# Three edge sums of a graph network: waits by units of 16 tiles, and 15 padding tiles of a layer left out

**Profile.** The page is one execution under the profiler, slowest core; times in us unless marked ns, Lnnn a source line. Parts: engine busy times, 40 slices in busy tenths (PEclk is TensorE's granted clock), DMA queues, the critical chain, the costliest instruction groups (busy, mean ns, idle before and its releaser), DMA issues. The chain is left out here.

```text
span 18894.8 us, 198531 instructions
## 1 busy us (share of the span) xinstructions
PE 7735.9 (41%) x33299; PEld 6930.8 (37%) x33300; DVE 3706.3 (20%) x4254; ACT 2904.5 (15%) x13762; POOL 13516.1 (72%) x14217
## 2 busy tenths in 40 slices
PE   5443155434434334334335333434434434334333
PEld 2332144433334334334334333433433334334333
DVE  3225711111111111111112111111111111111113
ACT  2000111111111111111111111111111111111111
POOL 3772777777777777777773777777777777777774
PEclk8556555555555555555556555555555555555555
DMA  3212100000000000000002100000000000000001
GB/s 103 53 53 92 13 7 7 7 7 7 7 7 7 7 7 7 7 7 7 7 7 62 11 7 7 7 7 7 7 7 7 7 7 7 7 7 7 7 7 10
DMA packets 659321, 296.35 MB, mean 16 GB/s; under 512 B 351575, under 2 KB 628332, under 8 KB 657922
## 3 DMA queue, kind: packets, MB, share of 16 engines
q0 software_dynamic: 455680, 168.10, 8.2%
q1 hardware_dynamic: 202813, 124.51, 2.6%
q10 hardware_dynamic: 406, 0.09, 0.0%
HBM read 207.97 MB, written 87.17 MB: 16 GB/s over the span
## 5 line engine op out<-in xcount | busy, mean ns | idle before, releaser
L110 POOL DMA_INDIRECT l_rows<-table,l_idx x13312 | 12644.5, 950 | 4621.5 <-issue 4056.3
L1058 PE MATMUL l_ps<-l_rows,l_hot 128*128 x28160 | 6320.2, 375 | 146.5 <-issue 0.2
L1058 PEld LDWEIGHTS l_ps<-l_rows,l_hot 128*128 128x128 f32 x28160 | 6139.5, 330 | 471.2 <-issue 471.2
L1038 ACT ACTIVATE l_rows<-l_rows,all_big 128x16 f32<-128x16 f32 x13312 | 2662.4, 292 | 13550.8 <-DMA l_rows<-table,l_idx 13550.5
L1055 PE MATMUL l_ps<-l_zero 1*128 1x128 bf16 x1760 | 457.4, 260 | 9452.3 <-issue 9452.3
L1055 PEld LDWEIGHTS l_ps<-l_zero 1*128 1x128 bf16 x1760 | 175.3, 100 | 9590.6 <-issue 9590.6
L1091 DVE TENSOR_TENSOR all_big<-all_big,l_ps 128x128 f32 x1760 | 506.2, 288 | 13782.8 <-PE l_ps L1058 13782.8
L1097 DVE TENSOR_TENSOR l_hot<-l_ps,all_local 128x1024 f32<-128x1024 f32 x1760 | 2125.5, 1218 | 50.4 <-issue 49.8
L110 POOL DMA_INDIRECT s_rows<-table,s_idx x832 | 785.0, 944 | 317.9 <-issue 253.0
L559 PE MATMUL s_ps<-s_rows,s_hot 128*128 x1792 | 411.1, 421 | 0.0
L559 PEld LDWEIGHTS s_ps<-s_rows,s_hot 128*128 128x128 f32 x1792 | 379.9, 321 | 82.5 <-issue 82.0
(11 more groups left out here) (183 smaller groups left out, 1562.8 us busy)
## 6 DMA issues: line engine op xcount, KB each, us to landing
l_rows<-table,l_idx POOLq DMA_INDIRECT x13312, 2.3
table<-midt_out SPq DMA_DIRECT2D x49, 512.0 KB
table<-x1t_out SPq DMA_DIRECT2D x48, 512.0 KB, 2.6
table<-ed_out SPq DMA_DIRECT2D x48, 320.0 KB
s_rows<-table,s_idx POOLq DMA_INDIRECT x832, 2.6
idx_d<-ed_typ SPq DMA_DIRECT2D x2, 3328.0 KB, 10.1
l_idx<-idx_d SPq DMA_DIRECT2D x208, 32.0 KB, 1.8
ed_typ<-in_edge_type_dram SPq DMA_DIRECT2D x2, 2912.0 KB
```

The lines of the kernel that those rows point to most:

```text
L110: pool.indirect_dma_start(out=out[:, j, :], out_offset=None, in_=table, in_offset=bass.IndirectOffsetOnAxis(ap=idx[:, j:j + 1], axis=0)).t ...
L1038: last = nc.scalar.activation(at, at, ACT.Copy, scale=env.big0[:, bass.ds((i * RING + b) * SPAN + j, 1)])
L1058: last = nc.tensor.matmul(sums[g % 2][:, bass.ds((v % GROUP) * FEAT, FEAT)], hot[:, g % 2, j, :], rows[:, bass.ds(v // GROUP, 1), :].rearr ...
```

**Starting point.**

- time, median of 3 runs: 18901.5 us (18842.48, 18901.5, 18905.12)
- profiled execution, its own time: 18896.57 us
- its span, first to last instruction: 18894.8 us
- granted TensorE clock, mean: 0.519
- busy: PE / PEld / DVE / ACT / POOL: 41% / 37% / 20% / 15% / 72%
- DMA: 296.35 MB, 16 GB/s over the span

**Computes.**

```
Wg = W[edge_types - 1]                                  # layer 0: 5 edge types
msg = jnp.einsum('eoi,eib->eob', Wg, xr[src])
y = jax.ops.segment_sum(msg, dst, num_segments=Nn)      # plus a bias per edge type
...
# layers 1 and 2 (twice, relu between them): 8 edge types
agg = segment_sum((x[src] @ W[type]) / count[dst, type], dst)
out = agg + x @ root + b
...
x = layernorm(x + layer0(x))
x = layernorm(x + log_softmax(layer2(relu(layer1(x)))))
```

**Patch.** A unit of 16 tiles takes the place of the span (layers 1 and 2) and of the block (layer 0) in three places: each unit's gathers count on a semaphore of their own, ScalarE waits for, scales and reports one unit at a time, and TensorE waits before each 16 steps for the unit that the last of these steps names. In layer 0 TensorE no longer waits for `landed`: ScalarE, which had no part in this layer, waits for each unit and adds 1 to `arrived`; when it has gone through all its rounds it adds 416 more, so that steps past the last tile pass. In layers 1 and 2 the last unit gathers and scales only its first tile (`LAST_UNIT` = 1): the other 15 hold padding. For that the last turn of GpSimd's and ScalarE's loop is written out behind it. The transfers, the matmuls and VectorE's work on the steps stay as they are.

The sizes (16 tiles, 4 units to a span of 64, 2 to a block of 32) and `need`:

```diff
+UNIT = 1 << UNIT_BITS
+UNITS = SPAN // UNIT
+LAST_UNIT = FULL_TILES + 1 - (TILES - UNIT)
+UNITS0 = SPAN0 // UNIT
...
-            st(nc.vector.tensor_scalar(need[:, :], step_i[:, SPAN - 1:SPAN], SPAN_BITS, None, ALU.logical_shift_right))
+            st(nc.vector.tensor_scalar(need[:, :], step_i[:, UNIT - 1::UNIT], UNIT_BITS, None, ALU.logical_shift_right))
```

Layer 0, GpSimd:

```diff
-                fetch(pool, rows[:, b * SPAN0:(b + 1) * SPAN0], env.table0, idx[:, b], SPAN0, landed[b])
+                for u in range(UNITS0):
+                    at = b * SPAN0 + u * UNIT
+                    fetch(pool, rows[:, at:at + UNIT], env.table0, idx[:, b, u * UNIT:(u + 1) * UNIT], UNIT,
+                          landed[b][u])
```

Layer 0, ScalarE (new):

```diff
+            def body(b, turn, k):
+                for u in range(UNITS0):
+                    act.wait_ge(landed[b][u], (turn + 1) * (16 * UNIT))
+                    act.sem_inc(arrived, 1)
+            each_block(act, env.gate_t, NODES0, TILE_ROUNDS, body)
+            act.sem_inc(arrived, BLOCKS0 * UNITS0)
```

Layer 0, TensorE:

```diff
-                with pe.If(pe.value_load(env.gate_t[0:1, bass.ds(k, 1)]) < NODES0):
-                    pe.wait_ge(landed[b], (turn + 1) * (16 * SPAN0))
                 for g in range(per):
+                    if g % (UNIT // GROUP) == 0:
+                        need = pe.value_load(env.needs[0:1, bass.ds(k * UNITS0 + g // (UNIT // GROUP), 1)],
+                                             min_val=1, max_val=BLOCKS0 * UNITS0)
+                        pe.wait_ge(arrived, need)
```

Layers 1 and 2, SyncE:

```diff
-                    sp.wait_ge(landed[b], (i + 1) * (16 * SPAN))
+                    for u in range(UNITS):
+                        sp.wait_ge(landed[b][u], (i + 1) * (16 * UNIT))
```

GpSimd:

```diff
-            with pool.Fori(0, TURNS) as i:
+            def gather(i, b, last_unit):
+                pool.wait_ge(idx_in[b], (i + 1) * 16)
+                pool.wait_ge(free, i * RING + b + 1)
+                pool.sem_inc(claimed, 1)
+                for u in range(UNITS):
+                    at = b * SPAN + u * UNIT
+                    fetch(pool, rows[:, at:at + UNIT], table, idx[:, b, u * UNIT:(u + 1) * UNIT],
+                          last_unit if u == UNITS - 1 else UNIT, landed[b][u])
+            with pool.Fori(0, TURNS - 1) as i:
                 for b in range(RING):
...
+                    gather(i, b, UNIT)
+            for b in range(RING):
+                gather(TURNS - 1, b, UNIT if b < RING - 1 else LAST_UNIT)
```

ScalarE:

```diff
+            def scale(i, b, u, count):
+                act.wait_ge(landed[b][u], i * (16 * UNIT) + 16 * count)
+                for j in range(u * UNIT, u * UNIT + count):
...
+                last.then_inc(scaled, 1)
+            with act.Fori(0, TURNS - 1) as i:
                 for b in range(RING):
...
+                    for u in range(UNITS):
+                        scale(i, b, u, UNIT)
+            for b in range(RING):
+                for u in range(UNITS):
+                    scale(TURNS - 1, b, u, LAST_UNIT if b == RING - 1 and u == UNITS - 1 else UNIT)
```

TensorE:

```diff
+                    if g % (UNIT // GROUP) == 0:
+                        need = pe.value_load(env.needs[0:1, bass.ds(m * UNITS + g // (UNIT // GROUP), 1)],
+                                             min_val=1, max_val=TURNS * RING * UNITS)
+                        pe.wait_ge(scaled, need)
...
-            def wait_tiles(m):
-                need = pe.value_load(env.needs[0:1, bass.ds(m, 1)], min_val=1, max_val=TURNS * RING)
-                pe.wait_ge(scaled, need)
```

More of the change, by code:

```diff
@@ L64 @@
 CHUNK = TPW * CH
+LAST_UNIT = FULL_TILES + 1 - (TILES - UNIT)
+UNITS0 = SPAN0 // UNIT
+assert 0 < LAST_UNIT <= UNIT and ROUNDS * PER_ROUND * UNITS0 <= SPANS * UNITS
 assert TILES == TURNS * RTILES and TILES * P >= EDGES and STEPS >= FULL_TILES + WINS
@@ L168, in stage_edges @@
         gate_w = s.sb("gate_w", [P, 2], I32)
-        need = s.sb("need", [P, 1], I32)
+        need = s.sb("need", [P, UNITS], I32)
         got = s.sb("got", [P, 2, SPAN // PARTS, P], I32)
@@ L225, in _ @@
             sp.dma_start(env.gate_d.rearrange("(p j) -> p j", j=2), gate_w[0:SPANS, :]).then_inc(tables_out, 16)
-            sp.dma_start(env.need_d.rearrange("(p j) -> p j", j=1), need[0:SPANS, :]).then_inc(tables_out, 16)
+            sp.dma_start(env.need_d.rearrange("(p j) -> p j", j=UNITS), need[0:SPANS, :]).then_inc(tables_out, 16)
             sp.wait_ge(tables_out, 96)
@@ L507, in stage_sum0 @@
         idx_in = [s.sem(f"idx_in{b}") for b in range(RING0)]
-        landed = [s.sem(f"landed{b}") for b in range(RING0)]
-        claimed = s.sem("claimed")
+        landed = [[s.sem(f"landed{b}_{u}") for u in range(UNITS0)] for b in range(RING0)]
+        claimed, arrived = s.sem("claimed"), s.sem("arrived")
         block = s.block()
@@ L537, in body, with _ @@
                 pool.sem_inc(claimed, 1)
-                fetch(pool, rows[:, b * SPAN0:(b + 1) * SPAN0], env.table0, idx[:, b], SPAN0, landed[b])
+                for u in range(UNITS0):
+                    at = b * SPAN0 + u * UNIT
+                    fetch(pool, rows[:, at:at + UNIT], env.table0, idx[:, b, u * UNIT:(u + 1) * UNIT], UNIT,
+                          landed[b][u])
             each_block(pool, env.gate_t, NODES0, TILE_ROUNDS, body)
+        @block.scalar
+        def _(act):
+            def body(b, turn, k):
[4 more added lines that the diff above has]
+            act.sem_inc(arrived, BLOCKS0 * UNITS0)
         @block.tensor
@@ L987, in stage_layer @@
         idx_in = [s.sem(f"idx_in{b}") for b in range(RING)]
-        landed = [s.sem(f"landed{b}") for b in range(RING)]
+        landed = [[s.sem(f"landed{b}_{u}") for u in range(UNITS)] for b in range(RING)]
         norm = Norm(nc, env, s, ps, hot) if first_layer else None
@@ L1032, in _ @@
                 act.wait_ge(norm.list_read, norm.batches)
-            with act.Fori(0, TURNS) as i:
-                for b in range(RING):
[L1035 to L1040, removed]
+            def scale(i, b, u, count):
+                act.wait_ge(landed[b][u], i * (16 * UNIT) + 16 * count)
+                for j in range(u * UNIT, u * UNIT + count):
+                    at = rows[:, b * SPAN + j, :]
+                    last = nc.scalar.activation(at, at, ACT.Copy,
+                                                scale=env.big0[:, bass.ds((i * RING + b) * SPAN + j, 1)])
+                last.then_inc(scaled, 1)
+            with act.Fori(0, TURNS - 1) as i:
+                for b in range(RING):
+                    for u in range(UNITS):
[3 more added lines that the diff above has]
+                    scale(TURNS - 1, b, u, LAST_UNIT if b == RING - 1 and u == UNITS - 1 else UNIT)
         @block.tensor
@@ L1236, in gnn_layers @@
         env.firsts = s.sb("firsts", [1, GROUPS], I32)
-        env.needs = s.sb("needs", [1, SPANS], I32)
+        env.needs = s.sb("needs", [1, SPANS * UNITS], I32)
         with ExitStack() as early:
```

9 lines of the change are left out of this document (2 added, 7 removed).

**After the run.** Faster: a run takes 1.2% less time than it did.

| | before | after |
|---|---|---|
| time, median of 4 runs | 18903.31 us (18842.48 to 18909.19) | 18663.28 us (18636.28 to 18690.46) |
| profiled execution, its own time | 18896.57 us | 18688.35 us |
| its span | 18894.8 us | 18686.6 us |

The ratio is 0.9882, with a 95% interval of 0.9858 to 0.9906: the kernel became faster, by 1.2%.

What follows compares the result with a forecast made beforehand. GpSimd's gather queue was taken to bound layers 1 and 2, leaving the layers' tails to gain: -156.9 (layers 1 and 2) and -43.6 (layer 0) make -200.5 us, forecast 18,700. Range 18,640 to 18,750 us.

Steps and rivals of the forecast that it cites:

- Tails of layers 1 and 2: End of layers 1 and 2, after the last gathers: ends 78.5 and 78.4 us earlier, both together -156.9 us.
- the double unit: Units 430 and 431 of steps, both needing 408 units scaled: puts TensorE 15 us behind, caught up by unit 436.
- the second rival: End of layers: TensorE still comes 40 to 60 us late to the last units; 18,780 to 18,860 us; 6 in 100.
- the load and wait: TensorE's load of `need` and wait before each unit: between nothing and 1.38 us, taken as 0.6, unit 15.3 us.
- the gathers' pace: GpSimd's queue: 1.248 us a gather, kept; a rival had gathers 1.2% slower, 200 us, total 18,900; 4 in 100.
- Of this 18.7 are gathers left out, the rest waiting: Layer 2's tail: of 78.5 us gained, 18.7 credited to 15 padding gathers left out, the rest to shorter waits.
- Layer 0: End of layer 0: six groups after the last gather instead of twelve, last group 43.6 us earlier.
- ScalarE's relay: Layer 0, ScalarE passing on a landed unit to TensorE: estimated 0.3 us, between 0 and 1.
- A check: ScalarE going past one unwanted block or round at layer 0's end: 1.0 us each, 28 of them.
- ScalarE's walk: End of layer 0: forecast hidden with 4 us to spare; as rival it sets the end, 18,725 to 18,745; 13 in 100.
- TensorE as the bound: Layers 1 and 2: load and wait over 4.2 us grow a backlog each unit; at 5 us, 19,430; 4 in 100.
- Nothing for the rest: Extra `need` numbers, SyncE waits, 39 semaphores, second loop bodies: taken as nothing, up to 5 us together.

Runs made afterwards that it cites:

- layer 0 alone: Kernel before, with units in layer 0 only; layers 1 and 2 stay by spans of 64, padding gathered: median 18842.44 us, ratio 0.9983.
- units of 8: Changed kernel with units of 8 tiles, waits behind the register loads, last padding group of layers 1 and 2 left out: median 18626.42 us, ratio 0.9855.
- 14 loads: Changed kernel with `need` loaded 14 times instead of once ahead of each TensorE wait in layers 1 and 2: 23478.07 us, one run.
- 6 and 14 loads: Changed kernel with `need` loaded 6 or 14 times ahead of each TensorE wait in layers 1 and 2: 18998.15 and 23478.07 us, one run each.
- fine at the end: Changed kernel, but TensorE waits by units only in the last 6 of 110 spans, otherwise once a span: median 18659.88 us, ratio 0.9904.

**Why the prediction was right, and where it was off.**

**Sum.** Forecast -200.5 us for the profiled pair, measured -208.2. That it came so close is in part a balance: layers 1 and 2 gave 5.3 us less than forecast, the tail of layer 0 gave 1.3 more, and 11.7 came from where the forecast had nothing, 7.0 of them from the table of layer 1. The median came 37 us under the forecast because two of its four runs were some 50 us shorter than the others. One of the three times before had shown as much, and the range was stretched for it; but that the median lies inside is also luck of the draw, for those two runs, 18636.28 and 18638.20 us, are themselves below its lower end of 18,640.

**Tails of layers 1 and 2.** Forecast 78.4 us for each from gathers and waits together; measured 75.3 and 76.3. The order of events held: TensorE has caught up with the double unit by unit 436 (8.83 us idle ahead of its first group at 18498.31), waits for 437 and 438, and unit 439 follows 438 without a wait; so the second rival, which had it late at the end, is out. The terms: a group takes 7.25 us, not 7.35; the load and wait, taken as 0.6, cost 18553.52 - 18545.44 - 7.25 = 0.83; a unit 18553.52 - 18538.19 = 15.33, for 15.3; from the start of the last burst to the last add 18564.97 - 18530.33 = 34.6 us, for the 34.7 that the steps of the forecast make. What is missing is the gathers' pace, 3 to 4 us a layer in this execution; in the second profile of the changed kernel (8374.2 and 8288.2) it isn't missing.

**The padding.** "Of this 18.7 are gathers left out, the rest waiting" was wrong, though the sum it stood in was right. The 15 gathers do end 18.7 us earlier, but they aren't what TensorE waits for: alone they were worth nothing, and beside the units 2.3 to 5.8 us. By the forecast's own clock unit 415, on which unit 438 hangs, lands at the same time with padding or without. The second rival, too, counted 37 us for the padding: that term should have been none, and the rival's upper end 18,900. The gain is the waits: 72.1 and 72.2 us of the two layers with all padding gathered.

**Layer 0.** Forecast 43.6 us, measured 44.9 (44.1 in "layer 0 alone"). ScalarE's relay costs nothing to be seen: the first group after the last gather starts 7.21 us behind it, before 7.45. A check costs ScalarE 0.87 us, not 1.0, and the walk was hidden by 7 us, not 4.

**The rivals.** ScalarE's walk was not on the path here; it is with units of 8. TensorE as the bound is a real mechanism, shown with 14 loads, and the changed kernel is far from it at 0.83 us a unit. But the break-even of 4.2 us was worked out for layer 2 alone; in layer 1 the steps' late start takes about 1.2 us of it, and that had been in the trace of layer 1 to find. The gathers' pace did not change.

**Nothing for the rest.** No cost of the second loop bodies, SyncE's three waits more and the 39 semaphores can be found: the stage that follows layer 0 starts 29.1 us after its last add, before 29.2, and from the last add of layer 1 to the first gather of layer 2 it takes 148.5 us, before 149.9. What was missed here is a gain, the 7.0 us in the table of layer 1.

**What to carry to other kernels.**

Where a queue sets a layer's length, look at its last few waits: all that finer waits brought here was at the end, and what one removes from the queue counts only if the last waits hang on it. Before crediting an edit with a part of a sum, work out the sum without that edit. A consumer that starts late needs spare time per step to catch up, so the price that it can bear is less than the pace of its supply alone says.

**What was not expected of the hardware.**

**A register load.** Each further read of `need` costs TensorE 0.64 us (6 and 14 loads). The rows of register instructions (count, ns at the least, the median and the most, first and last start in us) show what is in it; the first is from the kernel with 14 loads, the second from the changed kernel:

```profile
L1089 PEldq TENSOR_LOAD <-all_needs x12320: 294/301/337, 2210.7 to 23338.0; - x199
...
L1091 PEldq TENSOR_LOAD <-all_steps x1760: 1915/1921/1944, 2210.0 to 18556.3; - x196
```

The load itself takes 0.30 us; the rest of the 0.64 is register arithmetic and the bound check that follow each. The eight numbers of a group come in one load of 1.92 us, with arithmetic and a check for each behind it. So the price of 0.43 us that was taken from the group's 3.4 us of idle fitted neither: the eight share one load, and with their arithmetic they take 4.4 us, part of which runs beside the matmuls of the group ahead. The kernel before has the single load too, at line 1064, with a median of 307 ns in its trace, where the prediction had only bounds for it. The Trainium skill, in "Advanced Engine Details and Errata", section "Control Flow Timing", gives about 108 ns for a compare-and-branch; ScalarE's walk shows that instruction at 45 ns at the median, and of a check's 0.87 us the load is 0.28, so that most of a check is neither.

**The clock in the first table.** What separates the two groups of runs lies in the table of layer 0, and both kernels show both. The first gather of layer 0 stands at 314 to 321 us in five of the profiles and at 366 to 376 in the other nine (one expectation has 330 us for the five, which is a later gather of theirs). From 75 us on TensorE works through this table, in the changed kernel as in "fine at the end", and a pair of its 128x512 f32 matmuls takes 1.9 to 2.1 us in both. In the one it stays so, in the other it drops to 1.02 at about 92 us. The two timelines, the changed kernel first:

```profile
95.14 1.91 PE L336 MATMUL ed_mul_ps<-ed_mix,ed_x_turned 128*128 128x512 f32 x2
```

```profile
93.84 1.02 PE L337 MATMUL ed_mul_ps<-ed_mix,ed_x_turned 128*128 128x512 f32 x2
```

The windows print a granted clock of 1.00 for both, and 23 matmuls of this line in 20 us against 40 (window, length, busy and count, clock, share of DMA, GB/s):

```profile
100.00:120.00 20.00, 14.99 (x23) 1.00 0.26 99
```

```profile
100.00:120.00 20.00, 15.11 (x40) 1.00 0.42 160
```

The first of these two is no measurement. The trace of the changed kernel holds no record of the clock before 420 us, and a window prints 1.00 where there is none. Where there are records, the two durations belong to the two levels. The table of layer 2 in the same execution, matmul pairs and windows, shows 1.91 us at 0.50, which is 1.2 GHz, and 1.02 us at 1.00, 2.4 GHz:

```profile
10122.36 1.91 PE L700 MATMUL midt_mul_ps<-midt_mix,midt_x_turned 128*128 128x512 f32 x2
10121.00:10124.00 3.00, 2.65 (x3) 1.17 (x4) 0.50 0.02 5
...
10126.91 1.02 PE L700 MATMUL midt_mul_ps<-midt_mix,midt_x_turned 128*128 128x512 f32 x2
10125.00:10228.00 103.00, 98.85 (x284) 49.81 (x284) 1.00 0.83 234
```

In the five profiles with the early start the first record of the clock, at 1.00, begins at 91 to 98 us, in "fine at the end" at 92.5, where its matmuls speed up; in the other nine none begins before 253 us. So by their pace the nine built the whole table of layer 0 at the lower level, and the five most of it at the higher. The mean of 0.519 for the kernel before counts its unrecorded start as full. What makes the clock rise there in one execution and not in the next was not found: TensorE does the same work ahead of 92 us in both, and no edit goes with it.
